# Dense tiles ahead of the last two gates, and accumulators added while the last two blocks run

**Profiler page.** How to read it: one execution, slowest core, us unless ns; L and a number is a source line. 1 busy time by engine, 2 the same in 40 slices (tenths; PEclk the granted TensorE clock), 3 DMA queues, 4 the chain that set the end, 5 groups by cost and what they waited for, 6 DMA issues and landing times.

```text
span 1619.1 us, 25621 instructions
## 1 busy us (share of the span) xinstructions
PE 1478.4 (91%) x6367; PEld 776.6 (48%) x6368; DVE 930.4 (57%) x2834; ACT 346.9 (21%) x697; POOL 469.4 (29%) x328
## 2 busy tenths in 40 slices
PE   5899999999996959999997399999999999999993
PEld 2345557654554634455443255555555555555551
DVE  7684542314345654549777666666666666666662
ACT  5421221200111223121023022222222222222220
POOL 0000000000002530006122345555455555555552
PEclk9999999999996989999998599999999999999997
DMA  8000010300124652210431067987978999988876
GB/s 258 1 1 1 1 53 1 116 1 16 32 80 156 219 157 75 76 38 11 137 96 58 27 150 185 255 236 191 259 164 240 309 281 261 307 244 204 205 198 107
DMA packets 142165, 218.83 MB, mean 135 GB/s; under 512 B 12100, under 2 KB 82587, under 8 KB 141756
## 3 DMA queue, kind: packets, MB, share of 16 engines
q1 hardware_dynamic: 113676, 148.68, 28.4%
q0 software_dynamic: 28432, 69.42, 20.0%
HBM read 178.41 MB, written 45.83 MB: 138 GB/s over the span
## 4 chain that ended last, share of the span: by engine, by line
PE 87%; DVE 6%; issue 2%; ACT 2%; DMA 1%; DVEq 1%; SPq 0%; POOL 0%; POOLq 0%; ACTq 0%
PE ps L1926 25%; PE ps L1832 15%; PE ps L1942 13%; PE ps L1759 8%; PE ps L1910 4%; PE ps L2062 3%; PE ps L2014 2%; PE ps L2016 2%; PE ps L1934 2%; PE ps L2155 2%; PE ps L1901 2%; PE ps L1804 1%; PE ps L1790 1%; PE ps L2079 1%; PE ps L1993 1%
## 5 line engine op out<-in xcount | busy, mean ns | idle before, releaser
L1926 PE MATMUL ps<-AT,T 128*128 x872 | 395.0, 596 | 1.0 <-ACT T L834 0.9
L1926 PEld LDWEIGHTS ps<-AT,T 128*128 128x128 f32 x872 | 158.1, 191 | 159.6 <-issue 159.6
L1942 PE MATMUL ps<-AT,T 128*128 x432 | 203.3, 593 | 0.0
L1146 DVE TENSOR_TENSOR T<-W 125x1280 bf16<-125x1280 bf16 x113 | 168.7, 1493 | 0.0
L733 POOL DMA_INDIRECT out<-T,W x54 | 86.9, 1609 | 144.9 <-DVE T L1183 134.9
L733 POOL DMA_INDIRECT layer_norm_rows<-T,W x54 | 85.7, 1586 | 131.5 <-DVE T L1183 124.3
L840 ACT ACTIVATE T<-ps 128x256 f32<-128x256 f32 x109 | 41.9, 384 | 335.2 <-PE ps L1926 335.2
L1832 PE MATMUL ps<-W,T 128*125 128x512 f32 x240 | 109.3, 610 | 2.8 <-DVE T L1596 2.3
L703 POOL DMA_INDIRECT T<-layer_norm_rows,W x56 | 97.8, 1746 | 41.4 <-DVE W L1166 25.2
L1832 PE MATMUL ps<-W,XNT 128*125 128x512 f32 x240 | 104.8, 592 | 0.0
L745 POOL CAST H<-cols 125x80 bf16<-125x80 f32 x1 | 0.3, 315 | 353.3 <-PE ps L1759 353.3
(11 more groups left out here) (373 smaller groups left out, 2147.5 us busy)
## 6 DMA issues: line engine op xcount, KB each, us to landing
AT<-in_w SPq DMA_DIRECT2D x192, 512.0 KB, 6.3
layer_norm_rows<-XN SPq DMA_DIRECT2D x20, 224.0 KB
W<-in_w1e SPq DMA_DIRECT2D x8, 512.0 KB, 4.5
W<-in_w2e SPq DMA_DIRECT2D x8, 512.0 KB, 5.7
X<-in_x SPq DMA_DIRECT2D x10, 250.0 KB
layer_norm_rows<-in_zeros_d SPq DMA_DIRECT2D x9, 256.0 KB, 4.7
T<-in_x SPq DMA_DIRECT2D x10, 224.0 KB
XN<-expert_rows SPq DMA_DIRECT2D x10, 224.0 KB
```

The costliest lines, as they stand in the source:

```text
L1146: V.tensor_tensor(m.hot[j], m.iota128.rearrange("p (a s) -> p a s", a=1).to_broadcast([NP, NT, SB]), m.shifted[j].rearrange("p (t a) -> p ...
L1926: last = mm(p, xt_[j][:, k * 128:(k + 1) * 128], weights(e, k * m.width, m.width), start=(m.gated and k == 0), stop=(k == KD - 1))
L1942: last = mm(psum[B_Y[j]][:, :], htb[j][:, c * 128:(c + 1) * 128], weights(e, KD * m.width + c * D, D), start=(c == 0), stop=(c == 1))
```

**Timings so far.**

| | us |
|---|---|
| median of 3 runs (lowest, highest) | 1618.2 (1617.52, 1621.22) |
| profiled execution: its own time | 1620.97 |
| profiled execution: its span | 1619.1 |
| TensorE busy in the span | 1478.4 (91%) |
| VectorE busy in the span | 930.4 (57%) |
| ScalarE busy in the span | 346.9 (21%) |
| GpSimd busy in the span | 469.4 (29%) |

**Computes.**

```python
xn = _layernorm(x)                     # 1250 x 512
x = x + gcn(xn) + linear_attention(xn) # attention ends in: y = xn + out @ Wo + bo, LayerNorm, gamma, beta
h = _layernorm(x)
scores = sigmoid(h @ gate_w.T)         # 64 experts
s = scores + gate_b                    # 8 groups of 8; best 4 groups by the sum of their top 2
idx = top_k(s within those groups, 8)  # 8 experts of each row
w = scores[idx] / sum(scores[idx]) * 2.5
for each row and each of its 8 experts e (at most 1024 rows an expert):
    x[row] += w * (silu(h[row] @ w1[e]) * (h[row] @ w3[e])) @ w2[e]
```

**Modification.** In the second layer, the order on TensorE was: out and gcn of tiles 0 to 3, out and gcn of tiles 4 to 7, gate 0, out 8, scores 0, out 9, gate 1, counts 0, gcn 8, scores 1, gcn 9, gate 2, scores 2, counts 1. It becomes: out and gcn of tiles 0 to 3, out of 4 to 7, gate 0, gcn 4, scores 0, gcn 5 to 7, out 8 and 9, counts 0, gcn 8 and 9, gate 1, scores 1, gate 2, counts 1, scores 2, the first part of counts 2. The plan of the PSUM banks follows that order. VectorE chooses group 0 ahead of the last rows of group 1, and weighs it ahead of the attention rows of tiles 8 and 9.

In the block loop of the 64 experts, GpSimd's queue leaves the last group of four blocks out of its loop: VectorE computes the number of whole groups before it. Two of the last four blocks are scattered as before; then the second accumulator is added to `out`, and the last two blocks are scattered into `out` one after the other. The two gathers that ran past the end are gone.

```diff
--- before.py
+++ after.py
@@ -132,6 +132,7 @@
         self.shift_done = sem(name + "_shift_done")
         self.index_step = sem(name + "_index_step")
         self.pool_passed = sem(name + "_pool_passed")
+        self.whole, self.whole_i = bcols[0:1, 10:11], bcols[0:1, 11:12].bitcast(I32)
         self.ew_in = [sem(f"{name}_ew_in{i}") for i in range(WSETS)]
         self.gathered = [sem(f"{name}_gathered{j}") for j in range(len(xg))]
 
...
@@ -419,7 +425,7 @@
         q_in, q_ready = sem("q_in"), sem("q_ready")
         routes_filled, norm0_ready = sem("routes_filled"), sem("norm0_ready")
         stage = sem("stage")
-        S_Z, S_MASK0, S_TABLE0, S_LAST, S_TABLE1 = 1, 2, 5, 6, 9
+        S_Z, S_MASK0, S_TABLE0, S_LAST, S_TABLE1, S_WHOLE = 1, 2, 5, 6, 9, 10
 
 
         routerw = SM[:, 1280:1312].rearrange("p (k e) -> p k e", k=KD)
@@ -717,28 +723,59 @@
                         pool.wait_ge(m.x_turned, b + 1 - m.deep + CREDIT)
                     gather(m, b % m.deep)
                 u = m.unroll
-                with pool.Fori(0, group_count(pool, m)) as i:
+                groups = group_count(pool, m)
+
+                def next_gather(i, b):
+                    pool.wait_ge(m.index_ready, i * u + (b + m.ahead + 1 + CREDIT))
+                    pool.wait_ge(m.x_turned, i * u + (b + m.ahead + 1 - m.deep + CREDIT))
+                    gather(m, (b + m.ahead) % m.deep)
+
+                def scatter(j, to):
+                    pool.sem_inc(m.pool_passed, 1)
+                    nc.gpsimd.indirect_dma_start(
+                        out=to, out_offset=bass.IndirectOffsetOnAxis(ap=m.idxs[j], axis=0), in_=ysb[j],
+                        in_offset=None, compute_op=ALU.add if m.gated else ALU.bypass
+                    ).then_inc(m.scattered[j], 16)
+
+                def step(i, b):
+                    j = b % 2
+                    next_gather(i, b)
+                    pool.wait_ge(m.y_scaled, i * u + (b + 1 + CREDIT))
+
+                    pool.wait_ge(m.scattered[j], i * (8 * u) + 16 * (b // 2 + 1))
+                    if not m.gated:
+                        pool.wait_ge(m.scattered[1 - j], i * (8 * u) + 16 * ((b + 1) // 2 + 1))
+                    scatter(j, m.sums[j])
+
+                whole = groups
+                if m.gated:
+                    pool.wait_ge(stage, S_WHOLE)
+                    whole = pool.value_load(m.whole_i, min_val=m.experts // u - 1, max_val=m.blocks // u)
+                with pool.Fori(0, whole) as i:
                     for b in range(u):
-                        j = b % 2
-
-                        pool.wait_ge(m.index_ready, i * u + (b + m.ahead + 1 + CREDIT))
-                        pool.wait_ge(m.x_turned, i * u + (b + m.ahead + 1 - m.deep + CREDIT))
-                        gather(m, (b + m.ahead) % m.deep)
-                        pool.wait_ge(m.y_scaled, i * u + (b + 1 + CREDIT))
-
-                        pool.wait_ge(m.scattered[j], i * (8 * u) + 16 * (b // 2 + 1))
-                        if not m.gated:
-                            pool.wait_ge(m.scattered[1 - j], i * (8 * u) + 16 * ((b + 1) // 2 + 1))
-                        pool.sem_inc(m.pool_passed, 1)
-                        nc.gpsimd.indirect_dma_start(
-                            out=m.sums[j], out_offset=bass.IndirectOffsetOnAxis(ap=m.idxs[j], axis=0), in_=ysb[j],
-                            in_offset=None, compute_op=ALU.add if m.gated else ALU.bypass
-                        ).then_inc(m.scattered[j], 16)
-                groups = group_count(pool, m)
+                        step(i, b)
+                if not m.gated:
+                    for j in range(2):
+                        pool.wait_ge(m.scattered[j], groups * (8 * u) + 16)
+                    for j in range(m.deep):
+                        pool.wait_ge(m.gathered[j], groups * (16 * u // m.deep) + 16 * len(range(j, m.ahead, m.deep)))
+                    return
+
+                for b in range(u - 2):
+                    step(whole, b)
+                for j in range(m.deep):
+                    pool.wait_ge(m.gathered[j], groups * 16 + (16 if j < 2 else 0))
                 for j in range(2):
-                    pool.wait_ge(m.scattered[j], groups * (8 * u) + 16)
-                for j in range(m.deep):
-                    pool.wait_ge(m.gathered[j], groups * (16 * u // m.deep) + 16 * len(range(j, m.ahead, m.deep)))
+                    pool.wait_ge(m.scattered[j], groups * (8 * u))
+                pool.sem_inc(m.pool_passed, 1)
+                for a, b in ((0, 640), (640, 1200), (1200, N)):
+                    pool.dma_start(out[a:b, :], xf0_d[a:b, :], accum_op=ALU.add, max_dma_last_dim=4 * D
+                                   ).then_inc(merged, 16)
+                pool.wait_ge(merged, 48)
+                for b in range(u - 2, u):
+                    pool.wait_ge(m.y_scaled, whole * u + (b + 1 + CREDIT))
+                    scatter(b % 2, out)
+                    pool.wait_ge(m.scattered[b % 2], groups * (8 * u) + 16)
 
             def fill_routes(m):
 
@@ -787,11 +824,6 @@
                         nc.gpsimd.tensor_tensor(gate, gate, parts[i], ALU.subtract).then_inc(gates_split, 1)
                         pool.wait_ge(gates_split, 5 * b + 2 * i + 2)
             block_loop(m1, (rows_out, 16 * 4 * NT))
-            pool.sem_inc(m1.pool_passed, 1)
-            for a, b in ((0, 640), (640, 1200), (1200, N)):
-                pool.dma_start(out[a:b, :], xf0_d[a:b, :], accum_op=ALU.add, max_dma_last_dim=4 * D
-                               ).then_inc(merged, 16)
-            pool.wait_ge(merged, 48)
 
         def counts_of(eng, v, how_many):
 
@@ -997,16 +1029,19 @@
 
             mean_free(XN, yr, 0, u_ready)
             mean_free(XN, X, 0, xn_ready)
+            turned_part(0)
             mean_free(XN, yr, 1, u_ready)
-            turned_part(0)
-            mean_free(XN, X, 1, xn_ready)
             gates(0)
             scores(0)
+            mean_free(XN, X, 1, xn_ready)
+            mean_free(XN, yr, 2, u_ready)
             turned_part(1)
             gates(1)
-            mean_free(XN, yr, 2, u_ready)
+            roots(*TB[2])
             scores(1)
-            mean_free(XN, X, 2, xn_ready)
+            centred()
+            for t in range(*TB[2]):
+                centre(XN, X, t, xn_ready)
             turned_part(2)
             gates(2)
             scores(2)
@@ -1188,6 +1223,13 @@
 
                 one_hot(0, 1 + CREDIT, slice(0, 1))
                 u, deep, ahead = m.unroll, m.deep, m.ahead
+                if m.gated:
+
+                    link(V.tensor_scalar(m.whole, m.cuma[0:1, m.experts - 1:m.experts], 1.0 / u,
+                                         -(1.0 / u + (u - 1) / (2.0 * u)), ALU.mult, ALU.add))
+                    link(V.tensor_scalar(m.whole, m.whole, 8388608.0, -8388608.0, ALU.add, ALU.add))
+                    link(V.tensor_copy(m.whole_i, m.whole))
+                    dve.sem_inc(stage, 1)
                 indices(0, 1 + CREDIT, slice(0, 1))
                 one_hot(1, 2 + CREDIT, slice(1, 2))
                 for b in range(1, ahead):
@@ -1711,10 +1753,10 @@
             mixed(*TB[0])
             finished(*TB[0])
             mixed(*TB[1])
+            choose(0)
             finished(*TB[1])
-            choose(0)
+            weigh(0)
             mixed(*TB[2])
-            weigh(0)
             keep(0)
             finished(*TB[2])
             choose(1)
@@ -1845,11 +1887,16 @@
                               stop=stop and t == tiles[-1], skip_group_check=True)
                 return last
 
-            def ranks(m, key, t0, t1, there):
+            def ranks_of_earlier(m, key, t0, t1):
 
                 p = bank(key) if m is m1 or t0 == 0 else psum[pr.bank(key)]
                 p = p[0:NP, m.experts * (t0 if m is m0 else 0):][:, 0:m.experts * (t1 - t0)]
                 earlier_tiles(p, m, t0, t1, range(t0), True, False)
+                return p
+
+            def ranks(m, key, t0, t1, there):
+
+                p = ranks_of_earlier(m, key, t0, t1) if there else psum[pr.bank(key)][0:NP, 0:m.experts * (t1 - t0)]
                 if there:
                     pe.wait_ge(stage, there)
                 last = mm(p, m.before16, m.chosen[:, t0 * m.experts:t1 * m.experts], start=(t0 == 0),
@@ -2198,10 +2245,12 @@
             pe.wait_ge(scaled_ready, KD * NC)
             pe.wait_ge(act_used, pr.used(("agg2", KD - 1, NC - 1))[1])
             pe.wait_ge(L["wg"], 16)
+            def turn_part(b):
+                for t in range(*TB[b]):
+                    turn_tile(3, t)
+
             def gate(b):
                 t0, t1 = TB[b]
-                for t in range(t0, t1):
-                    turn_tile(3, t)
                 if b == 0:
                     pe.wait_ge(L["gw"], 16)
                 p = bank(("gate", b))
@@ -2226,23 +2275,29 @@
             def gcn_tile(t):
                 tile_product(("gcn", t), [(aggc, w4[2])])
 
-            for t0, t1 in TB[:2]:
```

(65 more changed lines are left out.)

**Predicted.** VectorE was taken to bound the second layer's end and DMA the tail; 3 us and 2 us, together about 5 us off 1618.2, gave 1613.5 us, range 1609 to 1618.5 us, with chance 0.70 for faster.

**Effect.** Run time stayed within half a per cent, down by 0.45%.

The changed kernel takes 1611.62 us, the median of 5 runs (1608.61 to 1616.86), against 1618.2 us before (1617.52 to 1621.22, 5 runs). The ratio is 0.9955, with a 95% interval of 0.9942 to 0.9967: faster by 0.45%, or 7.3 us with an interval of 5.3 to 9.4. The profiled execution after took 1616.86 us, with a span of 1614.6 us, so it was the slowest of the five.

The account below looks back on a forecast made before the run.

Parts of the forecast that it names:

- The second layer's end: Stretch until routing is done, paced by VectorE: savings of 5 us less charges of 2 us, so 3 us earlier.
- the wait of 1.56 us for GpSimd's products: VectorE, gcn sums of tiles 4 to 7: goes, since group 0's choice comes first and GpSimd has its products ready.
- The weighting's slow passes: VectorE weighting group 0 while GpSimd is quiet: passes of 1.19 and 1.45 us take about 0.2 and 0.4, 2 us less.
- The counts of the second group: Second layer's end: no longer behind the turned scores on TensorE, which removes VectorE's wait of 1.50 us.
- The charges: Second layer's end: costs set against the savings, a Sqrt table load and three tiny VectorE steps, 2 us together.
- The extra Sqrt table: ScalarE, between the second sigmoid and the last root: a table load estimated to cost 1.5 us of waiting.
- the wait for the first scores: VectorE, second layer's end: stays at 6.14 us, because gate, sigmoid and turning come no sooner.
- The three tiny steps ahead of the block loop: VectorE, before the second layer's block loop: added steps costing about 0.4 us.
- The tail: After the last matmul, all DMA: merge hidden for 12 us, scatters of 10 us laid behind it, 2 us gained.
- The merge: Kernel's end, adding the accumulators: about 20.4 us, from about 1586.4 to 1606.8 us, long after TensorE is done.
- The two scatters behind it: Kernel's end, after the accumulators are added: one after the other, 5.1 us each with the waits, until 1617.0 us.
- The strongest other way: Block loop's end: merge 5 us longer; reordered gates: ScalarE's queue eats VectorE's savings; 1621.5 us; slower had chance 0.09.

**Why the forecast was right, and where its terms were not.**

The forecast was 1613.5 us, within 1609 to 1618.5 us, and faster by about 5 us. Measured were 1611.62 us, and 7.3 us less by the ratio of runs (5.3 to 9.4). The direction and the range held, and the size of 5 us lies just below the interval. In the two changed stretches the profiles lost 6.3 and 2.8 us, 9.1 us together, where 3 and 2 us were forecast. Several terms behind the sum were mis-sized, mostly so that it came out too small.

**The main cause.** VectorE sets the pace at the second layer's end, and the new order takes its waits and its slow passes out of that chain. With the new order alone, in the kernel before, the time fell by 0.37% (interval 0.24 to 0.51), or 6.0 us, and the stretch of the second layer's end (last attention sum of tiles 4 to 7 to the block loop's first one-hot) shrank from 78.22 to 71.98 us. With the new tail alone it fell by 0.17% (0.07 to 0.27), or 2.8 us.

**The second layer's end was forecast 3 us shorter and came out 6.3 us shorter.** For tiles 4 to 7, the second group, the forecast had one term, the wait of 1.56 us for GpSimd's products. That wait did go, but the term was too small: it put the slowness of the sums beside those products at nothing. Their stretch on VectorE, gcn sums to norm, went from 14.3 to 10.2 us, because two sums of 1.74 and 1.60 us also fell to 0.7 us, and a gap of 0.75 us closed. GpSimd multiplies by gamma from 843.7 to 848.6 us now, while VectorE waits for scores anyway. When these products were held back to meet VectorE's sums again, the sums took 1.74 and 1.59 us again and their stretch 12.6 us. The whole stretch of the second layer's end then took 77.03 instead of 71.89 us. The Trainium skill, page "SBUF — State Buffer", section "SBUF: two separate sides", says that VectorE and GpSimd lock one shared pair of ports for whole instructions, where VectorE's instruction reads two inputs from SBUF or runs in a mode that uses two ports. For the first case the trace agrees: among the sums, only those with both inputs in SBUF slowed down (0.68 to 1.74 us), and those with one input in PSUM stayed at 0.75 us. Tiny passes with one input in SBUF slowed down too (0.17 to 1.19 us). Whether that is the second case, no run here shows.

**The weighting's slow passes** were forecast to give 2 us, and 2.05 us did vanish there (3.83 to 1.78 us). With the weighting put back alone behind the attention sums of the last two tiles, however, the stretch grew by only 0.6 us (71.89 to 72.47 us). The other 1.5 us had been paid at the last two tiles, which the forecast had charged to a table load alone. With the weighting ahead of them the second group's gate and sigmoid came later, and the last root with them.

**The counts of the second group** were forecast to save their wait of 1.50 us, and it went to zero. With them put back behind the turned scores, a wait of 1.29 us returned, and the stretch grew by 1.27 us.

**The charges.** The extra Sqrt table was estimated at 1.5 us of waiting. The wait shows as 0.57 us where 0.27 us are usual. But the stretch of the last two tiles grew by 1.5 us in all (7.46 to 8.96 us): the other 1.2 us are slower passes, 0.83 us of it a tiny pass that went from 0.17 to 1.00 us. These slower passes cost little by themselves. The last root began at 882.37 us, right when its table load ended (881.08 + 1.28), and 0.33 us after the tiny pass; a quick pass would only have waited longer. So ScalarE's queue, with the second group's sigmoid and the load ahead of the root, set the pace there. The size was right, but it hung on when that gate came: with the weighting put back, the load was still there, and the wait for the root was 0.27 us. The table load also left its old place, where it had held the norm of the last attention sums up for 0.96 us, now 0.27 us; the forecast left that out. It had also let the wait for the first scores stay at 6.14 us, and it grew to 6.68 us. With these the terms sum to what was measured: 4.1, 2.05, 1.5 and 0.7 us less, and 1.5 and 0.5 us more, or 6.3 us. The three tiny steps ahead of the block loop, charged with 0.4 us, cost nothing that shows: from the first one-hot to the first expert product it is 13.46 us before and 13.47 us after.

**The tail** was forecast 2 us shorter and came out 2.8 us shorter, by two errors of opposite sign, so its closeness is in part luck. The merge was charged with 20.4 us and took 16.9 us. Its transfer was no quicker: from its first row to its landing it took 16.3 us, and before some 16.2 us (17.5 us to the end, less the 1.3 us estimated below). But its first row came 0.6 us after the landing that it waits for, and not 3.0 us, and the end of the kernel no longer stands behind it. The two scatters behind it were charged with 5.1 us each, 10.2 us together; from the merge's landing to the end it is 13.0 us. An issue in this chain comes 0.9 us after the landing that it waits for, which makes 5.8 us a scatter, and I estimate some 1.3 us behind the last landing (13.0 less 0.9, 5.8 and 5.0), which the old merge's 20.5 us had held as well. What the forecast had right is the shape: the merge is hidden behind the last blocks, and what it saves is mostly laid out again for two scatters that must wait for each other.

**The strongest other way**, a merge slowed by the gathers and blocks beside it, didn't happen: from first row to landing it took as long there as alone at the end. The other half of it, gates and roots that wait on ScalarE's one queue, is real. It is what the last two tiles paid, 1.5 us here. It can grow: with GpSimd's products held back, the second gate took 5.99 instead of 3.54 us, and VectorE waited 3.04 us for the last root.

**What to carry to other kernels.**

When two engines share work in a chain, look for a wait of the pacing engine that nothing can shorten, and put the other engine's work beside it: here 5 us of GpSimd's products moved under a wait of 6.7 us, and the sums that they had slowed ran at full speed. A row whose duration is two or seven times that of its twins is a term like a wait, and should be summed like one, unless a wait right behind it would take up what it gives back, as at the last root here. When a serial step is pulled ahead of the end, charge what must then follow it one after the other, with the time from landing to next issue.

**What was not expected of the hardware.**

A tiny VectorE pass over 4 elements a partition took 1.19 us beside GpSimd, where it takes 0.17 us alone. The rows fit a wait for a whole GpSimd instruction and not a cost of the data: before, the pass ended at 873.31 us, and GpSimd's first of two products (2.50 us from 872.01 us) at about 873.26 us. After, the tiny pass of 1.00 us ended at 882.04 us, and GpSimd's product beside it at 882.02 us.

The same gate product of 8 matmuls took 3.54 us after 1.69 us of idle TensorE and 5.99 us after 4.10 us, with a granted clock of 0.97 and 0.66 in the ten microseconds around it. So a delay of 2.4 us on VectorE became one of 4.85 us. That the lower clock made the gate slow is read from these rows; the clock alone was not varied.

The merge by DMA, 2,500 KB added to `out`, was issued and landed within 16.9 us beside the last blocks. In both kernels with the old tail its first row comes 3.0 us after the last scatter's landing, and in all five with the new tail 0.6 us after the landing that it waits for. What makes the difference was not tried, and stays open.

The first layer's block loop, whose work the change leaves alone, took between 89.7 and 95.6 us over seven profiles. That spread of 6 us is nearly as large as the whole gain, so a single execution of this kernel can't show an effect of this size; its stretches can.
